# A spectral mixer with a top-2 expert layer: two token groups, rows dispatched by scatter, the spatial product made by VectorE from PSUM

## The edit

Tokens of pairs 0 to 3 (16 tiles) and of pairs 4 to 7 become two groups, and each group has its own slots: G_RUN = 39 tiles in G_STEPS = 20 steps, the last of them with one tile. The loop is now 40 steps with 78 tiles.

- **Pair stage.** VectorE multiplies `star` with the spatial banks straight from PSUM (`spatial`, semaphore `b_ud`); ScalarE's copies and GpSimd's products are gone. ScalarE normalises the tokens (`normalise_tokens`) with a scale and a shift that GpSimd makes, into rows `XR` of 130 numbers: 128 values, the token's number and its best expert. In rounds 3 and 5 VectorE picks experts for 8 tiles (`choose`), TensorE ranks them in rounds 4 and 6 (`rank`), VectorE makes their destination rows (`place`) and in round 6 the tables of group 0 (`tables`). From round 4 on GpSimd sends rows out by four indirect writes a round (`dispatch`). The loop over pairs is written out.
- **Dispatch.** Each tile of tokens is scattered twice, once for each expert, to `xs_dram`, where each expert has a region; 16 plus 16 writes for a group. SyncE fills the padding after each expert's last row (`pads`), reads a register from a table for it, and in the loop reads each tile with a plain read whose row comes from a register (`load`). The one-hot tables are gone. VectorE makes the scatter indices of y in the loop from the rows' own two extra numbers (`slots`).
- **The loop.** GpSimd has two scatters a step, and for steps 2 to 13 two dispatches of group 1. VectorE adds the results of group 0's pairs in eight of the later steps (`join`), whose results SyncE loads in the loop.
- **Weights.** w1 and w3 are loaded after the spatial product of pair 5, and the weight work stands around the last two gatings.

```diff
+GROUPS = 2
+ROW = DIM + 2
+REGION = G_TILES * P + P
+G_RUN = (2 * G_TILES * P + E * (P - 1)) // P
+G_STEPS = (G_RUN + 1) // 2
+PART_LOAD = G_STEPS + 8
+JOIN_AT = (G_STEPS + 7, G_STEPS + 9, G_STEPS + 13, G_STEPS + 15)
...
@@ SyncE
+            def pads(g):
+                sp.wait_ge(S["q_tables"], g + 1)
+                for e in range(E):
+                    sp.reg_load(row_reg, pad_at[0:1, g * E + e:g * E + e + 1])
+                    row = sp.snap(row_reg, min_val=0, max_val=GROUPS * G_ROWS - P)
+                    sp.dma_start(xs_dram[ds(row, P), :], io["pads"][e * P:(e + 1) * P, :]).then_inc(S[f"pad_in{g}"], 16)
+            def load(j):
+                wait_step(sp, x_low_done, (j - BUFS) // 2)
+                sp.reg_load(row_reg, tile_rows[0:1, j:j + 1])
+                row = sp.snap(row_reg, min_val=0, max_val=GROUPS * G_ROWS - P)
+                sp.dma_start(xg_all[:, j % BUFS, :], xs_dram[ds(row, P), :]).then_inc(S[f"g_x{j % BUFS}"], 16)
...
+            pads(0)
             sp.wait_ge(S["b_cross"], 2 * PAIRS)
             sp.dma_start(w2s, io["w2"]).then_inc(S["w2_in"], 16)
-            for b in range(BUFS):
-                sp.wait_ge(S[f"y_out{b}"], 16 * len(range(b, RUN_TILES, BUFS)))
...
+            sp.wait_ge(S["pad_far"], 16 * GROUPS)
+            sp.wait_ge(S["pad_in0"], 16 * E)
+            sp.wait_ge(S["d_out0"], 16 * 2 * G_TILES)
+            for q in range(STEPS):
+                if q == BUFS // 2:
+                    pads(1)
+                if q == G_STEPS:
+                    sp.wait_ge(S["pad_in1"], 16 * E)
+                    sp.wait_ge(S["d_out1"], 16 * 2 * G_TILES)
+                for j in tiles(q):
+                    load(j)
+                if q == PART_LOAD:
+                    results_out(G_RUN - 1)
+                    for i in range(2):
+                        load_results(i)
...
@@ GpSimd
-            def spatial(i, u):
-                for j in range(2):
-                    pool.wait_ge(S["b_sw"], i * 2 + j + 1)
-                    wait_done(pool, S["b_vt"], i * 2 - 2)
-                    pool.tensor_tensor(u_c[u][j], star_at(j, i), sw_c[j], ALU.mult).then_inc(S["b_u"], 1)
...
+            def dispatch(n, batch):
+                pool.wait_ge(S["q_place"], batch + 1)
+                for m in range(n):
+                    g, t, k = next(places)
+                    pool.indirect_dma_start(xs_dram, bass.IndirectOffsetOnAxis(ap=idx_dispatch[:, g, k, t:t + 1], axis=0),
+                                            XR[:, g * G_PAIRS + t // 4, t % 4, :], None).then_inc(S[f"d_out{g}"], 16)
             def phase_b(i, u):
...
+                if i > 0:
+                    inv_std_tokens(i - 1, 1 - u)
+                if i + 1 < PAIRS:
                     spectral(i + 1, 1 - u)
+                if i >= 4:
+                    dispatch(4, 0)
...
+            inv_std_tokens(PAIRS - 1, 1)
+            dispatch(G_TILES, 1)
...
+            dispatch(8, 2)
+            for p in range(2, STEPS + 2):
+                for j in tiles(p - 2):
+                    scatter(j)
+                if p < 14:
+                    dispatch(2, 2)
...
@@ ScalarE
-            def spatial(i):
-                for j in range(2):
-                    act.wait_ge(S["b_w"], i * 6 + j + 1)
-                    wait_done(act, S["b_u"], i * 2 + j - 1)
-                    act.activation(sw_c[j], ps_w[j][:, :], ACT.Copy).then_inc(S["b_sw"], 1)
...
+            def normalise_tokens(i, u):
+                if i == 0:
+                    act.wait_ge(S["q_token"], 1)
+                act.wait_ge(S["b_shift"], i + 1)
+                for t in range(4):
+                    op = act.activation(XR[:, i, t, 0:DIM], T[:, 4 * i + t, :], ACT.Identity,
+                                        bias=shift[:, u, t:t + 1], scale=rstd[:, u, t:t + 1])
+                op.then_inc(S["b_norm"], 1)
...
@@ TensorE
-                        (("b_sw", i * 2 + 1),), (("b_sw", i * 2 + 2),), (("b_p", i * 2 + 1),))
+                        (("b_ud", i * 2 + 1),), (("b_ud", i * 2 + 2),), (("b_p", i * 2 + 1),))
...
+            def rank(batch, g, t0, t1, i):
+                pe.wait_ge(S["q_tri"], 3)
+                pe.wait_ge(S["q_count"], batch + 1)
+                pe.wait_ge(S["b_t"], i)
+                n = t1 - t0
+                out = rank_at(n + 1)
+                for t in range(t1):
+                    at = max(t - t0, 0)
+                    pe.matmul(out[:, at:n + 1, :], ones[:, :], q_cnt[:, g * G_TILES + t, :].unsqueeze(1).to_broadcast(
+                        [P, n + 1 - at, E]), start=(t == 0), stop=False)
...
@@ VectorE
+            def spatial(i, u):
+                for j in range(2):
+                    dve.wait_ge(S["b_w"], i * 6 + j + 1)
+                    wait_done(dve, S["b_vt"], i * 2 - 2)
+                    dve.tensor_tensor(u_c[u][j], star_at(j, i), ps_w[j][:, :], ALU.mult).then_inc(S["b_ud"], 1)
...
             def phase_b(i, u):
+                if i + 1 < PAIRS:
+                    spatial(i + 1, 1 - u)
                     filter_products(i + 1, 1 - u, 0)
+                if i > 0:
                     residual(i - 1, 1 - u)
+                if i + 1 < PAIRS:
                     filter_products(i + 1, 1 - u, 1)
+                if i == 4:
+                    place(0, 0, 0, G_TILES // 2)
+                if i == 6:
+                    place(1, 0, G_TILES // 2, G_TILES)
+                    tables(0)
+                if i >= 2:
                     logit_copy(i - 2, u)
+                if i in (3, 5):
+                    dve.wait_ge(S["q_iota"], 6 + BUFS)
+                    dve.wait_ge(S["b_logit"], i - 1)
+                    choose((i - 3) * 4, (i - 1) * 4)
...
+            def slots(q):
+                g = slice(tiles(q)[0], tiles(q)[-1] + 1)
+                b = slice(2 * q % BUFS, 2 * q % BUFS + len(tiles(q)))
+                other = q_pos[:, 2 * q % G_TILES:2 * q % G_TILES + len(tiles(q))]
+                then(dve.tensor_tensor(other, xg_all[:, b, DIM + 1], q_expert[:, g], ALU.not_equal))
+                dve.scalar_tensor_tensor(out=idx_scatter[:, g], in0=other, scalar=float(NTOK),
+                                         in1=xg_all[:, b, DIM], op0=ALU.mult, op1=ALU.add)
```

More of the change, by code:

```diff
@@ L310, in metaformer @@
+        q_one, q_rev, q_local, q_cpad, q_pend, q_step = (qn(E) for _ in range(6))
+        q_first = [qn(E) for _ in range(GROUPS)]
+        q_tile, q_wordf = qn(G_SLOTS), qn(WORDS)
+        q_power = area(rows[:].rearrange("p a b c -> p (a b c)"), 0)(G_SLOTS)
         ff = area(shared[:, :], 0)
-        xg = [ff(P) for _ in range(BUFS)]
+        xg_all = ff(BUFS * ROW).rearrange("p (b r) -> p b r", r=ROW)
+        xg = [xg_all[:, b, 0:DIM] for b in range(BUFS)]
         yo = ff(BUFS * P)
@@ L358, in tiles, with nth, use, rank_at @@
         def tiles(q):
-            return range(2 * q, min(2 * q + 2, RUN_TILES))
+            g, r = divmod(q, G_STEPS)
+            return range(2 * q, min(2 * q + 2, g * G_SLOTS + G_RUN))
+        def nth(j):
+            return j - (j // G_SLOTS) * (G_SLOTS - G_RUN)
+        def use(j):
+            return len([t for s in range(j // 2 + 1) for t in tiles(s) if t <= j and t % BUFS == j % BUFS])
+        def rank_at(n):
+            return ps_rank[:, 0:n * E].rearrange("p (t e) -> p t e", e=E)
         def x_turned(q):
@@ L421, in _ @@
                 sp.dma_start(rw2[HALF * g:HALF * g + HALF], io["rw2"]).then_inc(S["route_in"], 16)
+            for g in range(GROUPS):
+                sp.dma_start(xs_dram[g * G_ROWS + E * REGION:(g + 1) * G_ROWS, :], io["pads"][E * P:2 * E * P, :])\
+                    .then_inc(S["pad_far"], 16)
             sp.wait_ge(S["coef_zero"], 1)
@@ new lines, in _, with load_results, results_out @@
+            y_pairs = y_dram[0:2 * NTOK, :].rearrange("(k i p q) d -> k i p (q d)", k=2, p=P, q=4)
+            def load_results(i):
+                for k, y in enumerate((ya[i], yb[i])):
+                    sp.dma_start(y, y_pairs[k, i]).then_inc(S[f"c_in{i}"], 16)
+            def results_out(last_tile):
+                for b in range(BUFS):
+                    sp.wait_ge(S[f"y_out{b}"], 16 * use(max(t for t in range(last_tile + 1) if t % BUFS == b and t in tiles(t // 2))))
+            pads(0)
@@ L742, in _ @@
             act.activation(q_exp, q_diff, ACT.Exp).then_inc(S["q_exp_done"], 1)
-            for k in range(4, len(w_chunks)):
+            for k in range(W1_CHUNKS + 3, len(w_chunks)):
                 weight_low(k)
@@ L778, in weigh @@
                                       scale=mix[:, k, 4 * i + t:4 * i + t + 1])
-            for i in range(PAIRS):
+            for i in range(G_PAIRS, PAIRS):
                 act.wait_ge(S[f"c_in{i}"], 32)
@@ L1249, in _ @@
+            spatial(0, 0)
             filter_products(0, 0, 0)
@@ L1307, in _ @@
+            tables(1)
             dve.wait_ge(S["q_exp_done"], 1)
@@ L1367, in _ @@
                 op.then_inc(S["f_dve"], 1)
+                for i in range(G_PAIRS):
```

(6 more changed lines are left out.)

518 lines of the change are left out of this document (241 added, 277 removed).

## What the kernel has to compute

```python
# x: layer norm over channels, then
xp = star_scale * square(relu(xc @ w_pw1.T)) + star_bias       # 256 channels
xf = rfft2(xp)
weight = einsum('bfc,hwf->bhwc', routeing, cw)                  # 4 filters mixed per image and channel
spatial_weight = einsum('bfc,hwf->bhwc', spatial_routeing, spatial_weights)
out = xp * spatial_weight + irfft2(xf * weight)                 # the "spatial" and the "spectral" product
x = x + out @ w_pw2.T
# tokens t = 4096 x 128, layer norm, then 8 experts, the best 2 of each token
weights, indices = top_k(xf @ gate_w.T, 2); weights = softmax(weights)
h = silu(xf @ w1[e].T) * (xf @ w3[e].T)                         # 384 wide
y = h @ w2[e].T
t = t + sum over the two experts of weight * y
```

## Baseline

| | us |
|---|---|
| median of 3 runs (lowest, highest) | 434.74 (433.69, 437.81) |
| the profiled execution, whole | 437.45 |
| its span | 435.7 |
| TensorE busy | 359.9 (83%) |
| GpSimd busy | 232.8 (53%) |
| VectorE busy | 228.7 (52%) |
| ScalarE busy | 166.6 (38%) |

### One profiled run, no edit

The page is one execution under the profiler, slowest core; times in us unless marked ns, Lnnn a source line. Parts: engine busy times, 40 slices in busy tenths (PEclk is TensorE's granted clock), DMA queues, the critical chain, the costliest instruction groups (busy, mean ns, idle before and its releaser), DMA issues.

```text
span 435.7 us, 7026 instructions
## 1 busy us (share of the span) xinstructions
PE 359.9 (83%) x2198; PEld 288.6 (66%) x2198; DVE 228.7 (52%) x556; ACT 166.6 (38%) x326; POOL 232.8 (53%) x255
## 2 busy tenths in 40 slices
PE   1999999963999999859946999999999989989500
PEld 0666666322588888745635999988888888878500
DVE  3376544363479999934972444443334334333147
ACT  2445544322132322145303545444334344434146
POOL 3374342434776555410017577777777777777600
PEclk9999999995899999977955999999999999999955
DMA  7950000035212331571001111111111111112178
GB/s 243 268 127 2 2 0 0 2 84 114 56 42 72 92 90 60 182 257 70 0 6 49 38 54 51 55 50 51 53 56 48 53 52 48 56 50 56 47 260 321
DMA packets 16934, 35.04 MB, mean 80 GB/s; under 512 B 4468, under 2 KB 6152, under 8 KB 16392
## 3 DMA queue, kind: packets, MB, share of 16 engines
q1 hardware_dynamic: 11048, 24.94, 18.6%
q0 software_dynamic: 4544, 9.32, 6.8%
q10 hardware_dynamic: 1312, 0.40, 0.6%
HBM read 21.02 MB, written 9.37 MB: 70 GB/s over the span
## 4 chain that ended last, share of the span: by engine, by line
PE 47%; POOL 23%; issue 10%; DMA 9%; DVE 8%; ACT 2%; SPq 1%; ACTq 0%; POOLq 0%; DVEq 0%
POOL shared L597 11%; POOL y_dram L602 11%; PE psum L823 8%; PE psum L1034 6%; PE psum L912 4%; PE psum L804 3%; PE psum L812 3%; PE psum L1018 3%; PE psum L973 3%; PE psum L888 3%; DMA shared<-tn_dram,idx_gather 2%; PE psum L937 2%; DVE xn L1076 2%; DMA rwc<-in_rwc 2%; PE psum L1009 2%
## 5 line engine op out<-in xcount | busy, mean ns | idle before, releaser
L597 POOL DMA_INDIRECT shared<-tn_dram,idx_gather x71 | 69.0, 972 | 58.7 <-DVE idx_gather L1318 37.3
L602 POOL DMA_INDIRECT y_dram<-shared,idx_scatter x71 | 70.1, 987 | 26.2 <-issue 19.8
L754 ACT ACTIVATE shared<-psum 128x384 f32<-128x384 f32 x71 | 34.8, 491 | 51.5 <-PE psum L1034 50.9
L1034 PE MATMUL psum<-RS,xgt_hl 128*128 x142 | 52.4, 369 | 0.7 <-issue 0.6
L1034 PE MATMUL psum<-w_hi,xgt_hl 128*128 x142 | 48.7, 343 | 0.0
L1076 DVE TENSOR_SCALAR xn<-T,mv,rstd 128x128 f32<-128x128 f32 (+1 forms) x64 | 41.5, 734 | 5.4 <-POOL rstd L510 5.4
L1336 DVE COPY shared<-psum 128x256 f32<-128x256 f32 (+1 forms) x36 | 15.2, 421 | 54.8 <-PE psum L1001 49.9
L1034 PE MATMUL psum<-w_lo,xgt_hl 128*128 x142 | 36.9, 341 | 0.0
L749 ACT ACTIVATE xgt_hl<-psum 128x256 fp32r<-128x256 f32 (+1 forms) x36 | 13.7, 381 | 56.4 <-PE psum L1001 56.4
L1329 DVE TENSOR_TENSOR shared<-shared,psum 128x384 f32<-128x384 f32 x36 | 20.0, 554 | 27.5 <-ACT shared L754 27.5
L823 PE MATMUL psum<-xp,sp 128*64 128x256 f32 x288 | 33.7, 388 | 0.0
(11 more groups left out here) (180 smaller groups left out, 731.8 us busy)
## 6 DMA issues: line engine op xcount, KB each, us to landing
star<-y_dram SPq DMA_DIRECT2D x16, 256.0 KB, 5.6
star<-in_w SPq DMA_DIRECT2D x2, 1536.0 KB, 8.9
rw<-spec SPq DMA_DIRECT2D x8, 256.0 KB, 3.5
turned_b<-spec SPq DMA_DIRECT2D x8, 256.0 KB, 3.6
tn_dram<-xn SPq DMA_DIRECT2D x8, 256.0 KB, 2.1
out<-T SPq DMA_DIRECT2D x8, 256.0 KB, 3.4
spec<-in_w SPq DMA_DIRECT2D x1, 1536.0 KB, 6.6
shared<-in_sp_even SPq DMA_DIRECT2D x1, 1280.0 KB, 15.0
```

The costliest lines, as they stand in the source:

```text
L597: pool.indirect_dma_start(xg[j % BUFS], None, tn_dram, bass.IndirectOffsetOnAxis(ap=idx_gather[:, j:j + 1], axis=0)).then_inc(S[f"g_x{j % ...
L602: pool.indirect_dma_start(y_dram, bass.IndirectOffsetOnAxis(ap=idx_scatter[:, j:j + 1], axis=0), yo[:, j % BUFS * P:j % BUFS * P + P], Non ...
L754: act.activation(silu[j % 2], p_h1[j % 2][:, 0:HID], ACT.Silu).then_inc(S["f_silu"], 1)
L1034: mm = pe.matmul(h[:, 0:HID], xgt[j // 2 % 2][xs][:, j % 2 * P:j % 2 * P + P], w_hl[ws][:, cols], start=(n == 0), stop=(n == 2))
```

## Measured

Change in run time: -4.8%.

The changed kernel takes **414.75 us** (median of 4 runs, 413.40 to 415.89), the kernel before 435.66 in the same series: a ratio of 0.952, 95% interval 0.946 to 0.958. Forecast were 419 us and a range of 409 to 428. The profiled execution took 414.78 us with a span of 413.0, so nothing stands between it and the median; that of before stood 2.7 us above its own.

The account below looks back on a forecast made before the run. GpSimd's gathers and scatters (5.15 us a step) were taken to bound the loop, VectorE the pair stage; -9.2 + 3.1 - 3.5 + 0.5 - 6.4 = -15.5 us gave 422 profiled, 419 against the median; range 409 to 428.

Parts of the forecast that it names:

- Pair stage: Before the loop: 67.5 us from first to last projection, the last one starting at 189.1.
- The stalls behind `choose`: Pair stage, rounds 4 and 6: choose ahead of the spatial products stalls TensorE 1.8 us each time, bounds 0 and 3.1.
- `rank` with 17 products: Pair stage: rank adds 9, then 17 products of some 0.145 us each, 1.3 and 2.4 us.
- The 1.4 us at the start: Start of pair stage: VectorE's first spatial products ahead of what TensorE awaits cost 0 to 2.7 us, taken as 1.4.
- Dispatch: Between pair stage and loop: GpSimd's last write starts at 215.1, landed 217.5; first product 225.0 against 234.21, -9.2 us.
- c: SyncE's queue: one tile load with register load, check and DMA costs 0.56 to 1.6 us, taken as 1.1.
- The stall of 16c - 14.5: Loop start: tiles 8 and 9 wait behind eight loads and eight pads, +3.1 us; nothing below c = 0.91.
- The loop: Expert loop: TensorE's 4.33 us bounds steps; 165.4 us against 168.95, -3.5; waiting for group 1's dispatch adds 0.5.
- The end: After the loop: VectorE ends a fourth pair instead of an eighth, -6.4 us; 14.6 us from the first last load.
- the short queue: SyncE's register loads overlap DMA issue (c at or below 0.9), choose stalls TensorE little: 411 to 413 us; chance 0.24.
- The third: Rival: VectorE's small routing operations wait out GpSimd products, pair stage and tables grow 4 to 6: 424 us; chance 0.10.
- The slower rival: Loop: SyncE becomes its engine if c exceeds 2.16 us; 459 us at c = 2.4; chance 0.04.

Follow-up runs that it names:

- the halves: The changed kernel with each tile read in two halves, each with its own register load: 430.75 us, 0.986 of the kernel before.
- the quarters: The changed kernel with each tile read in four pieces, each with its own register load: 525.92 us, 1.206 of the kernel before.
- early pads and late: The halves with group 1's eight pads behind tile 7 (early, 430.75 us) or moved behind tile 31 (late, 424.04 us).

## Looking back

### Why the prediction was right

The forecast was that GpSimd's gathers leave the loop and TensorE's 4.33 us bounds it, that the way to the loop gets some 9 us shorter, and that half of the end goes. All of it happened. In the profiled execution the first product came 11.4 us sooner (forecast 9.2), from there to the last step's product took 3.8 us less (forecast 3.5 less, but 3.6 of stalls on top), and what follows took 7.5 us less (forecast 6.4). By its own steps:

- **Pair stage.** Forecast 67.5 us from first to last projection, measured 67.3. This is partly luck. Rounds were forecast at 7.8, 9.1, 9.1, 12.2, 9.1, 12.6, 7.6 and came at 7.8, 9.0, 8.9, 11.7, 8.8, 13.7, 7.5 us. The stalls behind `choose` were 1.97 and 2.64 us (forecast 1.8 each); `rank` with 17 products took some 0.7 us, not 2.4; and the drop of the clock behind the second stall added 1.3 us on the inverse transforms and 0.4 on the transposes. One miss made up for another. The 1.4 us at the start did not come at all: the first projection stands at 120.25, as before.
- **Dispatch.** Last indirect write forecast to start at 215.1, measured 214.43; landing 2.29 us.
- **c, a load on SyncE.** Taken 1.1 from bounds 0.56 and 1.6, measured 0.83. This is the term that was mis-sized most. A read of a fixed row took 0.49, so register load and check add 0.34; the chain has the register load (0.28 us) and the issue (0.35) of a tile one behind the other and not overlapped. The first product came at 222.85 instead of 225.0: 0.8 of it since the dispatch had landed at 216.72 instead of 217.5, 0.5 from c, and the rest, 0.8, since transposing and lowering two tiles took 4.5 us where 5.3 was put. Of the 1.5 us by which the last projection was early only 0.8 arrived, because GpSimd still had the dispatches of round 7 to send (to 192.84). The stall of 16c - 14.5 = 3.1 us behind the pads became 0.2. The formula gives a pad the price of a load; apart it is 8 loads and 8 pads less 14.5, which is 8 x 0.83 + 8 x 1.00 - 14.5 = 0.1 here. For the halves it gives 8 x 1.95 + 8 x 0.97 - 14.5 = 8.9, and the early pads cost 10.8 there (8.2 in front of the first copy, 2.6 in the next gap); what it lacks is the lower clock behind the wait.
- **The loop.** Steps of 4.31 against 4.33. From the first product to the last step 165.1 us; forecast 165.4 plus 3.1 and 0.5. The last write of group 1's dispatch starts at 295.98, where 305 was forecast for its landing, and its tiles were never waited for: in the whole loop TensorE waited for its first two tiles alone.
- **The end.** 13.6 us from the first of the last loads, forecast 14.6.
- **The median.** The sum was off by 7 us on the profiled execution (-15.5 forecast, -22.7 measured), each of its parts too cautious; setting it against the median, which stands 2.7 us below that execution, hid part of that. That 414.75 lies only 4 us from the forecast is in part luck.

The price of `rank` came from a reading that was wrong: both products are listed as 128x72, but in the row taken for it (L992) each takes other weights, and their loads fill the time; `rank` multiplies with the same ones each time, and its loads are a quarter as long (the first line is of the kernel before; why they are was not tested):

```profile
213.54 4.35 PEld L992 LDWEIGHTS psum<-shared 128*128 128x128 f16 x32 [0.47 <-DVE shared L1304]
```
```profile
176.43 0.54 PEld L1008 LDWEIGHTS psum<-r,ones 128*128 128x128 f16 x16 [0.15 <-issue]
```

Of the rivals, the short queue (c at or below 0.9, 411 to 413) was closer than the forecast in its price, and I had given it half the chance; the time fell between the two. Its mechanism, a register load that overlaps the issue, did not come. The middle of two far bounds was not a reason for 1.1. The third, GpSimd and VectorE holding each other up, is real and small. VectorE's timeline in round 6: the first product of `choose` with two inputs in SBUF (L1300) takes 1.24 us and then, when GpSimd has ended, 0.23:

```profile
165.09 2.51 POOL L621 TENSOR_TENSOR shared<-shared 128x512 f32<-128x512 f32 x2
```
```profile
166.19 0.22 DVE L1299 TENSOR_REDUCE r<-logits 128x8 f32<-128x64 f32 x1
166.44 1.24 DVE L1300 TENSOR_TENSOR xn<-logits,r 128x64 f32<-128x64 f32 x1
167.72 0.23 DVE L1301 TENSOR_TENSOR xn<-xn,r 128x64 f32<-128x64 f32 x1
...
169.07 0.23 DVE L1300 TENSOR_TENSOR xn<-xn,r 128x64 f32<-128x64 f32 x1
```

GpSimd's two products end at 167.60, VectorE's operation at 167.68. In the `choose` ahead of round 4 the same line took 0.57. That is 0.35 and 1.0 us on TensorE's path, once a `choose`, where the rival had two or three waits of 1.2 each and a total of 4 to 6. The reduction ahead of it, with one input, took its usual 0.22 beside the same product. The page "SBUF — State Buffer" of the Trainium skill (section "SBUF: two separate sides") says that such an operation and GpSimd's keep each other out; the trace agrees for the two-input one. One input is no safeguard for every operation, though. In `place` of round 6 a product with two inputs took 0.62 us instead of 0.29 and a cast with one input 0.81 instead of 0.17, ending at 179.28 where GpSimd's product ends at 179.24, and with `choose` further back a scalar operation and a cast of `tables`, both with one input, took 0.91 and 1.21:

```profile
176.70 2.54 POOL L621 TENSOR_TENSOR shared<-shared 128x512 f32<-128x512 f32 x2
```
```profile
178.47 0.81 DVE L1321 CAST idx_dispatch<-r 128x16 uint32<-128x16 f32 x1
```

That 1.0 us is off TensorE's path, but GpSimd's statistics of pair 6 wait behind `tables`, and its dispatches behind them; how much of it reaches the loop no run shows. GpSimd multiplies only 2.5 us a round once its spatial products are gone, so such a wait can't last long.

The slower rival did not come, and the quarters show that it was well described: SyncE at 3.4 us a tile is the loop's engine, and the kernel is 21% slower than the one before.

### What to carry to other kernels

Before taking work off an engine, count who else in its queue uses the time: here GpSimd's gathers cost 0.82 us a step only because they stood in line with the scatters, and plain reads in SyncE's queue made them free, at 0.83 us each with TensorE needing 2.16 a tile. When small operations go in front of a product that frees a bank, price the wait of the engine behind the bank, not the operations; moving them one place back won 2 us of the 4.6 that TensorE had waited, and filling idle slots of the queue that sets the next stage won 3; the two can't be ranked by their times.

### What the runs showed of the hardware

A load with its address from a register costs SyncE 0.83 us for 128 rows, where one from a fixed row costs 0.49; a piece of 64 rows costs 0.97 and of 32 rows 0.86. Smaller pieces are no cheaper to issue.

A stall of 2.64 us in a busy stretch was followed by a drop in the granted clock (0.88 on the mean from 166 to 180 us), and eight inverse transforms took 3.20 instead of 1.89 us; in the two other profiles of this kernel they took 3.37 and 3.49 behind stalls of 2.74 and 2.64. With `choose` further back, where no wait in the round is longer than 0.92, the drop was gone. A stall of 1.97 us in round 4, ahead of a stretch as busy, brought none. At the start of the loop, after 9 us with nothing to do, the granted clock was 0.50 from 219 to 226 us, the lower of the two levels, and the expert products took 0.52 us where 0.34 is usual:

```profile
210.00:219.00 9.00, 0.21 (x1) 0.00 (x0) 3.17 (x11) 0.60 (x1) 6.86 (x8) 0.71 0.19 59
219.00:226.00 7.00, 4.76 (x14) 3.81 (x15) 1.68 (x7) 2.54 (x4) 4.96 (x6) 0.50 0.53 124
```

So the wait for the dispatch costs more than its own length, and so did the waits of 6.9 and 3.7 us inside the loop of the halves, early pads and late. The same happened before the loop of the kernel before, whose first products also took 0.52, and the difference between the two kernels doesn't hold it.
